# Attention stacks interleaved in steps of four rows: three fills in place of six, paced by the landed maxima, bulk loads issued first

### What does this kernel compute?

```python
q, k, v = heads(x @ Wq.T), heads(x @ Wk.T), heads(x @ Wv.T)
scores = jnp.where(causal, -jnp.inf, q @ k.T / jnp.sqrt(hd))
x = _layernorm(x + merge(jax.nn.softmax(scores) @ v) @ Wp.T)
w, sel = jax.lax.top_k(jax.nn.softmax(x @ router_w.T), 2)
w = w / w.sum(-1, keepdims=True)
coeff = jnp.sum(jax.nn.one_hot(sel, E) * w[..., None], axis=1)
h = _silu(einsum('th,eih->eti', x, gate_w)) * einsum('th,eih->eti', x, up_w)
x = _layernorm(x + einsum('eth,te->th', einsum('eti,ehi->eth', h, down_w), coeff))
```

### What does the change do?

The rows of a stack are interleaved: a head has 64 partitions, of which every fourth one belongs to one part (piece 0, 1, 2 of a fill) and the fourth to the negated maxima and to constants. A piece is one transfer to 32 partitions, all the partitions of its residue, so a fill is three transfers in place of six; the bytes of a fill stay. Matmuls of both scores take 64 rows where they took 48 and 50. All of a stack's rows are set to constants first, by VectorE for the first ones and by GpSimd for the others (ZS). Fills 3 to 5 wait until the maxima of groups 0 to 2 have landed. x, wp and wd are loaded on SyncE's queue right after the first loads; before, GpSimd issued them within the plan. GpSimd's constants for the expert layer move from the start to a later place (KO); the order of the plan is changed, with GH and GL earlier and more spread out. The weights of q and k are stored and loaded by chunk.

```diff
-HI_ROWS = 3 * HD
-ROWS = HI_ROWS + 2
+PARTS = 4
 CHUNKS = B * KC
 FILL_OF = [0, 1, 2, 2, 3, 4, 5, 5]
-FILLS_BY = {"SP": (), "ACT": (), "POOL": (0, 1, 2, 3, 4, 5)}
+PIECES_OF_FILL = 3
...
+FI.0.1 PJ.0.6 PH.0.2 FI.0.2 FI.1.0 PL.0.2 PJ.0.7 FI.1.1 PJ.1.0 FI.1.2 PH.0.3 FI.2.0 PL.0.3 PJ.1.1
+FI.2.1 PJ.1.2 PH.1.0 FI.2.2 ZS.0.0 PL.1.0 PJ.1.3 S1.0.0 PH.1.1 S1.0.1 MX.0.0 ZS.0.1 S1.0.2 VP.0.2
+MX.0.1 VP.0.3 ZS.0.2 PL.1.1 S1.0.3 VC.0.1 S1.0.4 MX.0.2 PJ.1.4 MX.0.3 ZS.0.3 PJ.1.5 S1.1.0 PH.1.2
+MX.0.4 S1.1.1 PJ.1.6 KO.0.0 MX.1.0 PJ.1.7 S1.1.2 PL.1.2 PH.1.3 S1.1.3 MX.1.1 NM.0.0 NH.0.0 NE.0.0
+NL.0.0 PL.1.3 VP.1.0 ND.0.0 MX.1.2 VP.1.1 S1.1.4 VC.1.0 MX.1.3 S1.2.0 VP.1.2 MX.1.4 FI.3.0 S2.0.0
+VP.1.3 FI.3.1 EX.0.0 MX.2.0 FI.3.2 NM.1.0 S2.0.1 NH.1.0 S1.2.1 VC.1.1 NE.1.0 NL.1.0 S2.0.2 MX.2.1
+EX.0.1 LG.0.0 ND.1.0 LG.0.1 EX.0.2 S1.2.2 PM.0.0 S2.0.3 MX.2.2 LG.0.2 PV.0.0 EX.0.3 LG.0.3 S1.2.3
+PM.0.1 S2.0.4 MX.2.3 S1.2.4 FI.4.0 EX.0.4 PV.0.1 FI.4.1 FI.4.2 MX.2.4 GH.0.0 S2.1.0 GH.0.1 S1.3.0
+PM.0.2 EX.1.0 PM.0.3 MX.3.0 PV.0.2 NM.2.0 S2.1.1 GH.0.2 PV.0.3 NH.2.0 EX.1.1 S1.3.1 NE.2.0 NL.2.0
+S2.1.2 MX.3.1 OC.0.0 PM.1.0 S1.3.2 ND.2.0 EX.1.2 OT.0.0 MX.3.2 S2.1.3 PV.1.0 GH.0.3 EX.1.3 ON.0.0
...
-        def fill(eng, g, u):
-
-            n, a = divmod(u, 2)
+
+
+        def fill(pool, g, n):
+
             head = FILL_OF.index(g)
             b, c = head // NQ, head % NQ // 2
-            if u == 0:
-                eng.wait_ge(ones_set, head // 2 + 1)
-                after(eng, "PH", b, 2 * c)
-                after(eng, "PH", b, 2 * c + 1)
-            elif a == 0:
-                after(eng, "PL", b, 2 * c + n - 1)
+            if n == 0:
+                if head == 0:
+                    pool.wait_ge(rows_set, 2)
+                elif head == 2:
+                    pool.wait_ge(rows_set, 3)
+                    pool.wait_ge(consts, ROWS_SET)
+                elif head >= NQ:
+                    pool.wait_ge(later, 2 * (head // 2 - 1))
+                after(pool, "PH", b, 2 * c)
+                after(pool, "PH", b, 2 * c + 1)
+                if g >= 3:
+                    pool.wait_ge(nm_in[1], 32 * (g - 2))
+            else:
+                after(pool, "PL", b, 2 * c + n - 1)
             parts = (slice(1, 3), slice(0, 3, 2), slice(1, 4, 2))[n]
             if c == 0:
-                r, heads = HALF * a + HALF // 2 * (head % 2), slice(2 * (head % 2), 2 * (head % 2) + 2)
-                src = qk[b][r:r + HALF // 2, parts, c, :]
+                j = head % 2
+                heads, src = slice(2 * j, 2 * j + 2), qk[b][j:P:2, parts, c, :]
             else:
-                heads = slice(0, QH)
-                src = qk[b][HALF * a:HALF * a + HALF, parts, c, :]
-            row = HALF * a + HD * n
-            eng.dma_start(stack[2 * b + c][row:row + HD, heads, :, :].bitcast(F32), src.bitcast(F32)).then_inc(filled[g], 16)
+                heads, src = slice(0, QH), qk[b][:, parts, c, :]
+            pool.dma_start(stack[2 * b + c][n:P:PARTS, heads, :, :].bitcast(F32), src.bitcast(F32)).then_inc(filled[g], 16)
...
-            for k in range(KC):
-                sp.dma_start(xT[:, k, 0:S], xT_d[:, k, 0:S]).then_inc(ld_xT[k], 16)
-            sp.dma_start(wqkv[:, 2], wqkv_d[:, 2]).then_inc(ld_w[2], 16)
+            sp.dma_start(xT[:, 0, 0:S], xT_d[:, 0, 0:S]).then_inc(ld_xT[0], 16)
+            sp.dma_start(wv[:, :, :], wv_d).then_inc(ld_wv, 16)
             sp.dma_start(xT[:, :, S:2 * S], xT_d[:, :, S:2 * S]).then_inc(ld_xT[KC], 16)
             sp.dma_start(wr_raw[:, :, :], wr_d).then_inc(ld_wr, 16)
+            sp.dma_start(x[:, 0:NT, :], x_d[:, 0:NT, :]).then_inc(ld_x[0], 16)
+            sp.dma_start(wp[:, :, :], wp_d).then_inc(ld_wp, 16)
+            sp.dma_start(x[:, NT:2 * NT, :], x_d[:, NT:2 * NT, :]).then_inc(ld_x[1], 16)
+            sp.dma_start(wd_raw[:, :, :], wd_d).then_inc(ld_wd, 16)
...
-                    row = HI_ROWS + n
+                    row = PARTS * n + PARTS - 1
                     for p in range(2):
-                        sp.dma_start(stack[g // 2][row:row + HALF + 1:HALF, 2 * (g % 2) + p, 1, :].bitcast(F32),
+                        sp.dma_start(stack[g // 2][row:P:HALF, 2 * (g % 2) + p, 1, :].bitcast(F32),
...
+            make(nc.gpsimd.memset(stack[1][:, :, 1].bitcast(F32), 0.0))
+            assert made == ROWS_SET
...
+                elif step == "ZS":
+                    n, side = KC + u // 2, u % 2
+                    nc.gpsimd.memset(stack[n][:, :, side].bitcast(F32), 1.0 - side).then_inc(later, 1)
+                elif step == "KO":
+                    make(nc.gpsimd.memset(minus_half[:, :], -0.5))
...
-            act.dma_start(wqkv[:, 1], wqkv_d[:, 1]).then_inc(ld_w[1], 16)
-            act.dma_start(wqkv[:, 0], wqkv_d[:, 0]).then_inc(ld_w[0], 16)
+            act.dma_start(wqk[:, 0], wqk_d[:, 0]).then_inc(ld_wqk[0], 16)
+            act.dma_start(xT[:, 1, 0:S], xT_d[:, 1, 0:S]).then_inc(ld_xT[1], 16)
+            act.dma_start(wqk[:, 1], wqk_d[:, 1]).then_inc(ld_wqk[1], 16)
...
-            for n in range(CHUNKS):
-                nc.vector.memset(stack[n][:, :, 0].bitcast(F32), 1.0).then_inc(ones_set, 1)
+            for n, side in ((0, 0), (0, 1), (1, 0)):
+                nc.vector.memset(stack[n][:, :, side].bitcast(F32), 1.0 - side).then_inc(rows_set, 1)
...
-                        pe.wait_ge(filled[FILL_OF[g]], 96)
+                        pe.wait_ge(filled[FILL_OF[g]], 16 * PIECES_OF_FILL)
...
-                                rows, h = slice(HALF * a, HALF * a + ROWS), 2 * (g % 2) + q
+                                rows, h = slice(HALF * a, HALF * a + HALF), 2 * (g % 2) + q
```

More of the change, by code:

```diff
@@ L47 @@
 IDENT_MADE = 5
-CONSTS = IDENT_MADE + 2
+ROWS_SET = IDENT_MADE + 1
+CONSTS = ROWS_SET + 2
 CONSTS_ALL = CONSTS + E + 8
@@ new lines @@
+PM.0.2 EX.1.0 PM.0.3 MX.3.0 PV.0.2 NM.2.0 S2.1.1 GH.0.2 PV.0.3 NH.2.0 EX.1.1 S1.3.1 NE.2.0 NL.2.0
+S2.1.2 MX.3.1 OC.0.0 PM.1.0 S1.3.2 ND.2.0 EX.1.2 OT.0.0 MX.3.2 S2.1.3 PV.1.0 GH.0.3 EX.1.3 ON.0.0
+S1.3.3 S2.1.4 GH.0.4 PM.1.1 MX.3.3 S1.3.4 GH.0.5 FI.5.0 EX.1.4 PV.1.1 FI.5.1 MX.3.4 S2.2.0 FI.5.2
+GH.0.6 S1.4.0 EX.2.0 PM.1.2 MX.4.0 NM.3.0 S2.2.1 PM.1.3 NH.3.0 PV.1.2 EX.2.1 S1.4.1 NE.3.0 GL.0.0
+NL.3.0 PV.1.3 MX.4.1 GL.0.1 GH.0.7 S2.2.2 ND.3.0 OC.1.0 S1.4.2 PM.2.0 EX.2.2 S2.2.3 MX.4.2 GL.0.2
+OT.1.0 PV.2.0 GL.0.3 EX.2.3 ON.1.0 GL.0.4 S1.4.3 GH.0.8 S2.2.4 PM.2.1 GH.0.9 MX.4.3 S1.4.4 GH.0.10
@@ new lines @@
+PM.2.2 EX.2.4 PV.2.1 GL.0.5 MX.4.4 PV.2.2 GH.0.11 S2.3.0 PM.2.3 S1.5.0 EX.3.0 GL.0.6 NM.4.0 PV.2.3
+MX.5.0 GL.0.7 S2.3.1 NH.4.0 OC.2.0 NE.4.0 S1.5.1 GL.0.8 NL.4.0 EX.3.1 S2.3.2 MX.5.1 OT.2.0 GL.0.9
+ND.4.0 EX.3.2 S1.5.2 PM.3.0 ON.2.0 S2.3.3 GL.0.10 PV.3.0 EX.3.3 MX.5.2 GL.0.11 S1.5.3 PM.3.1 S2.3.4
+MX.5.3 S1.5.4 EX.3.4 PM.3.2 PV.3.1 MX.5.4 PM.3.3 PV.3.2 S2.4.0 S1.6.0 EX.4.0 NM.5.0 PV.3.3 MX.6.0
+NH.5.0 S2.4.1 OC.3.0 NE.5.0 S1.6.1 NL.5.0 EX.4.1 S2.4.2 MX.6.1 OT.3.0 ND.5.0 EX.4.2 PM.4.0 S1.6.2
+ON.3.0 S2.4.3 PV.4.0 EX.4.3 MX.6.2 OTR.0.0 PM.4.1 S1.6.3 OA.0.0 PM.4.2 S2.4.4 MX.6.3 OTR.0.1 EX.4.4
@@ new lines @@
+PV.4.1 OA.0.1 PV.4.2 PM.4.3 S1.6.4 Y.0.0 MX.6.4 Y.0.1 PV.4.3 YA.0.0 S2.5.0 OC.4.0 S1.7.0 YT.0.0
+EX.5.0 Y.0.2 MX.7.0 RS.0.0 Y.0.3 S2.5.1 YA.0.1 S1.7.1 EX.5.1 LN.0.0 NM.6.0 NH.6.0 PM.5.0 S2.5.2
+NE.6.0 YT.0.1 EX.5.2 PV.5.0 S2.5.3 NL.6.0 RS.0.1 MX.7.1 ND.6.0 OT.4.0 EX.5.3 LN.0.1 S1.7.2 PM.5.1
+S2.5.4 PM.5.2 PV.5.1 ON.4.0 WH.0.0 WH.0.1 WL.0.0 PV.5.2 MX.7.2 WH.0.2 XT.0.0 WL.0.1 WH.0.3 XH.0.0
+WL.0.2 S1.7.3 WH.0.4 XL.0.0 WH.0.5 WL.0.3 MX.7.3 XT.0.1 EX.5.4 WL.0.4 XH.0.1 S1.7.4 WL.0.5 S2.6.0
+XL.0.1 PM.5.3 EX.6.0 MX.7.4 RL.0.0 PV.5.3 LC.0.0 S2.6.1 OC.5.0 RT.0.0 S2.6.2 EX.6.1 RK.0.0 GG.0.0
@@ new lines @@
+GG.0.1 EX.6.2 PM.6.0 S2.6.3 SG.0.0 PV.6.0 TH.0.0 GA.0.0 EX.6.3 NM.7.0 S2.6.4 RW.0.0 GP.0.0 NH.7.0
+PM.6.1 EX.6.4 GP.0.1 NE.7.0 NL.7.0 PM.6.2 PV.6.1 GM.0.0 PM.6.3 ND.7.0 RC.0.0 PV.6.2 RD.0.0 PV.6.3
+GG.1.0 OC.6.0 OT.5.0 GG.1.1 ON.5.0 S2.7.0 SG.1.0 OT.6.0 EX.7.0 GA.1.0 S2.7.1 GP.1.0 ON.6.0 EX.7.1
+S2.7.2 GP.1.1 EX.7.2 PM.7.0 S2.7.3 GM.1.0 CB.0.0 PV.7.0 EX.7.3 HM.0.0 S2.7.4 HH.0.0 PM.7.1 CB.1.0
+GG.2.0 HM.1.0 EX.7.4 PM.7.2 PV.7.1 HL.0.0 HH.1.0 PV.7.2 GG.2.1 GP.2.0 PM.7.3 SG.2.0 GP.2.1 HL.1.0
+GA.2.0 PV.7.3 GM.2.0 GG.3.0 OC.7.0 CB.2.0 GG.3.1 HM.2.0 GP.3.0 SG.3.0 OT.7.0 HH.2.0 GA.3.0 GP.3.1
@@ new lines @@
+HL.2.0 ON.7.0 GG.4.0 GM.3.0 OTR.1.0 OTR.1.1 OA.1.0 GG.4.1 OA.1.1 CB.3.0 SG.4.0 Y.1.2 HM.3.0 Y.1.3
+GA.4.0 HH.3.0 HL.3.0 Y.1.0 YA.1.1 Y.1.1 YT.1.1 GP.4.0 YA.1.0 RS.1.1 GP.4.1 YT.1.0 GG.5.0 GG.5.1
+LN.1.1 RS.1.0 DN.0.0 SG.5.0 GM.4.0 DN.0.1 LN.1.0 CB.4.0 GP.5.0 HM.4.0 GP.5.1 GA.5.0 XT.1.1 HH.4.0
+XT.1.0 XH.1.1 GM.5.0 HL.4.0 DN.1.0 XH.1.0 XL.1.1 DN.1.1 XL.1.0 DN.2.0 RL.1.0 DN.2.1 LC.1.0 DN.3.0
+RT.1.0 DN.3.1 RK.1.0 DN.4.0 DN.4.1 TH.1.0 CB.5.0 GG.6.0 RW.1.0 GG.6.1 HM.5.0 GP.6.0 SG.6.0 RC.1.0
+HH.5.0 GP.6.1 RD.1.0 HL.5.0 GG.7.0 GM.6.0 GG.7.1 CB.6.0 SG.7.0 DN.5.0 HM.6.0 DN.5.1 HH.6.0 YS.0.0
@@ new lines @@
+GP.7.0 GP.7.1 YS.0.1 RZ.0.0 GG.8.0 GG.8.1 GG.9.0 SG.8.0 LZ.0.0 RZ.0.1 GG.9.1 GG.10.0 HL.6.0 OU.0.0
```

(82 more changed lines are left out.)

14 lines of the change are left out of this document (7 added, 7 removed).

### Where does the old version spend its time?

One profiled execution on the slowest core, in us unless ns is written; L12 is line 12 of the kernel. 1 busy time (PEld: TensorE's weight loads), 2 busy tenths in 40 slices (PEclk: granted clock), 3 DMA queues, 4 the chain that ended last, 5 costly groups with the idle time before them and its releaser, 6 DMA issues.

```text
span 222.0 us, 2993 instructions
## 1 busy us (share of the span) xinstructions
PE 186.7 (84%) x1107; PEld 111.8 (50%) x1107; DVE 121.2 (55%) x239; ACT 81.0 (36%) x124; POOL 81.2 (37%) x143
## 2 busy tenths in 40 slices
...
GB/s 150 182 24 142 129 119 117 128 130 187 145 125 232 328 6 0 3 4 3 4 3 0 3 3 0 2 4 0 0 3 1 0 0 3 47 47 0 3 0 94
DMA packets 4989, 13.17 MB, mean 59 GB/s; under 512 B 1072, under 2 KB 1328, under 8 KB 4976
## 3 DMA queue, kind: packets, MB, share of 16 engines
...
## 4 chain that ended last, share of the span: by engine, by line
PE 71%; DMA 18%; DVE 4%; issue 3%; POOL 2%; ACT 1%; SPq 1%; DVEq 0%; POOLq 0%
PE unit L859 15%; DMA stack<-nm_hi 13%; PE bank L785 9%; PE unit L889 8%; PE unit L769 7%; PE unit L737 7%; PE unit L747 4%; PE bank L810 3%; DMA stack<-qk 3%; PE bank L719 2%; PE unit L706 2%; DMA early<-wqkv_dram 2%; PE bank L870 2%; PE bank L794 2%; PE bank L859 2%
## 5 line engine op out<-in xcount | busy, mean ns | idle before, releaser
L562 DVE TENSOR_REDUCE mx<-unit 128x2 f32<-128x1024 f32 (+3 forms) x56 | 49.4, 916 | 34.1 <-PE unit L747 31.7
L445 ACT ACTIVATE pt<-unit 128x1024 f32<-128x1024 f32 x32 | 32.4, 1024 | 36.1 <-PE unit L769 36.0
L375 POOL TENSOR_SCALAR_AFFINE_SELECT pt<-pt 128x512 f32<-128x512 f32 x32 | 19.9, 636 | 52.2 <-ACT pt L445 44.7
L769 PE MATMUL unit<-stack 50*128 50x512 f32 (+3 forms) x128 | 22.2, 413 | 18.8 <-issue 17.8
L859 PE MATMUL unit<-stack,qk 128*128 128x512 f32 x126 | 35.3, 410 | 0.5 <-DVE early L642 0.5
L769 PEld LDWEIGHTS unit<-stack 50*128 50x128 f32 x128 | 11.5, 210 | 31.4 <-issue 28.6
L737 PE MATMUL unit<-stack 48*128 48x512 f32 (+3 forms) x128 | 21.8, 401 | 5.7 <-DMA stack<-qk 4.5
L859 PEld LDWEIGHTS unit<-stack,qk 128*128 128x128 f32 x126 | 22.0, 188 | 8.0 <-issue 3.3
L785 PE MATMUL bank<-pt,vv 128*32 128x512 f32 (+3 forms) x256 | 25.1, 487 | 0.0
L737 PEld LDWEIGHTS unit<-stack 48*128 48x128 f32 x128 | 12.4, 225 | 17.8 <-DMA stack<-qk 5.1
L292 POOL DMA_DIRECT2D stack<-qk x36 | 19.9, 935 | 3.8 <-ACT qk L423 3.8
...
## 6 DMA issues: line engine op xcount, KB each, us to landing
stack<-qk POOLq DMA_DIRECT2D x24, 128.0 KB, 14.4
stack<-qk POOLq DMA_DIRECT2D x12, 256.0 KB, 19.9
...
out_dram<-x SPq DMA_DIRECT2D x4, 256.0 KB, 2.5
...
early<-wqkv_dram ACTq DMA_DIRECT2D x2, 256.0 KB, 5.8
early<-xT_dram SPq DMA_DIRECT2D x2, 256.0 KB, 5.5
```

Source lines behind the costliest of these rows:

```text
L375: nc.gpsimd.affine_select(out=v, in_=v, compare_op=ALU.is_ge, fill=0.0, base=0, pattern=[[0, QH], [1, P]], channel_multiplier=-1).then_inc ...
L445: nc.scalar.activation(p[:, :, u % 2, PT_AT[u]:PT_AT[u] + 512], scores[:, :, :], ACT.Exp, scale=SCALE).then_inc(done["EX"], 1)
L562: last = nc.vector.tensor_reduce(to, src, axis=AX.X, op=ALU.max)
L769: last = nc.tensor.matmul(scores[:, a, to:to + w], stack[g // 2][rows, h, 0, j * P:j * P + P], stack[g // 2][rows, h, 1, j * P:S], start=T ...
```

### How long did it take before?

| engine | busy us | share of the span |
|---|---|---|
| PE (TensorE matmul) | 186.7 | 84% |
| PEld (weight loads) | 111.8 | 50% |
| DVE (VectorE) | 121.2 | 55% |
| ACT (ScalarE) | 81.0 | 36% |
| POOL (GpSimd) | 81.2 | 37% |

### What did the forecast say?

TensorE's long serial chain was taken to set the end, delayed in attention by waits for the negated maxima behind fills. Group 1's second scores 22 us earlier, less 3, plus 1, gave 20 us: 204 us, range 196 to 213.

### Faster or slower?

New time over old: 0.8453, so faster.

The changed kernel takes 189.17 us (median of four runs, 188.2 to 192.04) where the kernel before takes 223.59 us in the same comparison: a ratio of 0.8453 with a 95% interval of 0.8361 to 0.8545. The forecast was 204 us, with 196 to 213 us; the gain is 34 us where 20 were expected. Medians are over all runs and ratios over the fast runs alone, so a ratio can differ a little from the quotient of two medians.

What follows compares the result with a forecast made beforehand.

Steps and rivals of the forecast that it cites:

- Suppose that the rate of a fill stays: GpSimd's fills: still 121 GB/s after the change, so fills 0 to 2 (3.1 MB) end near 42 us.
- 1 us for a faster one: Fills that write more partitions may run faster; counted as 1 us, since TensorE has other work in those waits.
- The waits for the maxima: Attention stage: TensorE's second scores wait for negated maxima, whose 4 KB transfers stand behind fills and take 14.61 and 13.38 us.
- the sum: Gain of 22 - 3 + 1 = 20 us: group 1's second scores earlier, less later maxima, plus faster fills.
- Taking back 3 us for what follows: Group 2's and 3's maxima stand behind gate weights and fills 4 and 5; 3 us lost, 8 us of matmuls covering.
- The strongest way to the other side: Early bulk loads overlap the first fill, four more maxima wait 5 us each; ends near 226 us; within 2% 0.05, slower 0.04.

### Why was the prediction wrong in size and right in place?

**The main cause is the rate of a fill, and most of it comes from which partitions a fill writes.** With the rows put back to 16 adjoining partitions for each part, in six transfers a fill, and all else of the change kept, the kernel took 215.94 us where the changed kernel takes 189.17 (ratios to the kernel before of 0.966 and 0.8453). Without pacing and with the bulk loads back among the fills, the same swap of rows moved the ratio from 0.9928 to 0.8721. Both are 12.1 points, 27 us of the 34. Fills cut into six transfers of the old size, but to every fourth partition, gave 194.0 us (0.8692). So 9.7 of the 12.1 points, about 22 us, go with the partitions that are written, and 2.4 points, about 5 us, with three transfers in place of six; whether those 5 us are GpSimd's time to issue fills (19.7 us for six transfers a fill, 11.8 for three) or the rate was not separated. By the share of time that packets took, GpSimd's queue moved 146 GB/s with the old rows and 299 with six spread transfers, for the same packets and bytes, and 349 with three. The last fill alone, which reads the same partitions either way, moved 114 GB/s into adjoining partitions (72 to 80 us) and 313 into every fourth (59 to 61 us). All of these kernels have the 64-row matmuls, so those are not the reason.

The Trainium skill, page SBUF — State Buffer, section "Door 1: The DMA port swizzle", says that a transfer's bandwidth goes by how many of 16 ports its partitions reach, that 16 adjoining partitions reach 4 of them, and that a range of all 128 reaches 16. This case's traces agree in direction: the DMA engines moved 121 GB/s between 24 and 38 us before, and the 1.57 MB of the last fill took 6.5 us from first issue to landing after the change (51.66 to 58.13 us) and 15.7 us with the old rows put back (67.44 to 83.14 us). The same page of the Trainium skill, in its section "Can I just issue two DMAs to hit both halves?", says that two transfers, one to each half, come to only 6% more than one, which by the 27.2 GB/s a port of its table under Door 1, for 8 ports, would be an estimated 231 GB/s. Here six such transfers, issued one behind the other, did better, with 313 GB/s for the last fill between 59 and 61 us. The measurement decides.

**"Suppose that the rate of a fill stays", and 1 us for a faster one: this step failed.** The new rows measured 27 us, some 22 of them by the partitions alone. The reason given for the 1 us was that TensorE has other work in the waits, which must be done all the same. The runs show that this work did not fill the waits: from the old rows to the new, with all else the same, TensorE's idle time fell from 31.6 to 15.7 us (span less busy time), and its busy time from 182.5 to 170.7 us, at a mean granted clock of 0.99 in place of 0.913. The forecast took 121 GB/s as the rate of engines that are busy throughout. (In the page before they are at 9 tenths or more from the fourth to the thirteenth of the 40 slices, not from the third to the fifteenth.) The same trace had shown otherwise, in the page's DMA queues of the kernel before:

```profile
q0 software_dynamic: 2944, 9.96, 28.0%
q1 hardware_dynamic: 1744, 2.50, 3.4%
```

GpSimd's queue (q0), with the fills and most bulk loads, has 9.96 MB in 28.0% of 222.0 us, 160 GB/s. SyncE's (q1), with loads at the start, the stores of the output and the small transfers of the maxima, has 2.50 MB in 7.5 us, 331 GB/s. And between 70 and 76 us, where GpSimd's queue had mostly bulk loads left, the DMA engines moved 394 GB/s. Such a difference asks what the transfers of the one queue do differently, and the diff's new partitions were the answer.

**The waits for the maxima were the right place.** The forecast had group 0's second scores start near 42 us and group 1's near 52. They start at 35.31 and 43.44 us; in the changed kernel with the old rows put back, which is the case that the sum described, at 43.90 and 54.07. So the order of transfers ahead of the maxima was read correctly.

**Taking back 3 us for what follows was too little at that rate.** With old rows and pacing, group 1's second scores start 20.4 us earlier than before (74.50 less 54.07), but the span ends 7.9 us earlier (222.0 less 214.1): 12.5 us are given back. The last fill, late in the new plan, was issued from 67.44 us and ended at 83.14 us; GpSimd's split of the gate weights waited 11.22 us for it, masks waited behind the split, and TensorE waited 10.10 us for a mask. The forecast had counted only what stood ahead of the small transfers, not who waits for the delayed fills. At the new rate the same split waits 3.3 us. This error of about 10 us (12.5 less 3) hid part of the 26 us (27 less 1) on the other side, so it was partly luck that the forecast came as near as it did.

**TensorE's busy time was taken as fixed.** It fell from 186.7 to 170.7 us, beside the 19.6 us less of time in which it was idle (35.3 to 15.7); the forecast's 20 us are about the idle part alone, but by coincidence, since with the old rows put back the idle time fell by only 3.7 us (35.3 to 31.6). The granted clock was 0.50 between 53 and 59 us and between 73 and 82 us before, the lower of its two levels (1.2 GHz), each time in or just after a long wait; after, it was 1.00 in every window read up to 108 us. The Trainium skill, page TensorE: Matmul & The Clock Gate, says in Part 1 that the lower clock is the default and that activity lifts it, and the rows agree. That the clock gained time by itself is not shown: filling the two waits of the kernel before with extra matmuls held it at 1.00 from 53 to 73 us and left the median at 222.32 us, beside 222.29. But in that run it fell to 0.51 from 73 to 82 us, and its times scatter from 215.75 to 223.91 us, so a few us for the clock stay open; the whole gain it cannot be.

**Pacing and the bulk loads first are worth about 6 us together** (0.8721 to 0.8453 with the new rows, 0.9928 to 0.966 with the old). Which of the two brings it was not separated. The rest of the change, the new plan with its later constants and the order of the first loads, is worth about 0.7 points, little beside the noise (0.9928, with an interval of 0.9879 to 0.9977).

**The strongest way to the other side did not happen.** The bulk loads did overlap the first fills, but at 365 GB/s between 8 and 14 us and 315 between 14 and 24 the first scores still started at 18.6 us where they had started at 23.3. Nor did the later maxima wait: after the change the list of TensorE's waits has none for them.
